# Expert-layer rows that carry their token number and gate, four weight buffers, and edge counting in numbered passes

## The diff under test

Token number (as 1250 minus the number, so that a zeroed slot is out of bounds) and gate become two words at the end of a token's row: the rows of `R2t` and of `scr_in1` are 770 words wide, the separate table, its scatter and its load are gone, and VectorE copies a block's two words out of the loaded block one block ahead. The output rows are stored as soon as each is done, no longer behind the scatter. Expert weights have four buffers, two of them loaded behind the scatter and the stores. In the counting, passes carry running numbers; a pass is signalled once, not in halves, the four low-part tiles are built in one instruction, and the edge columns for them are stored in another order. The windows stand behind projection rows 0 to 6; rows 7 to 9 are emptied by VectorE between the steps of the minimum. `max1` of head 0 stands behind h1 row 1, no longer row 5, and the first three exponentials of each attention layer are ordered anew among the h1 rows.

```diff
-PROJ_WINDOWS = (1, 2, 4, 5, 7, 8, 9)
+PROJ_WINDOWS = tuple(range(NW - 18))
...
-            if h == 0 and t == T // 2:
+            if h == 0 and t == 1:
...
+        M1 = R2t[:, :].rearrange("p (t d) -> p t d", t=T)
...
-        scr_in1 = nc.dram_tensor("scr_in1", ((MAXB + 1) * BLK, D), F32).ap()
-        scr_meta1 = nc.dram_tensor("scr_meta1", ((MAXB + 1) * BLK, 2), F32).ap()
+        scr_in1 = nc.dram_tensor("scr_in1", ((MAXB + 1) * BLK, D + 2), F32).ap()
...
-        FW = [CTt[:, 4608 * i:4608 * i + 4608] for i in range(2)]
+        FW = [CTt[:, 0:4608], CTt[:, 4608:9216], RTt[:, 0:4608], R1t[:, 0:4608]]
...
-            sp.wait_ge(sem("zeros_set"), 2)
-            load(scr_meta1.rearrange("(p r) two -> p (r two)", p=128), no_token, "slots_zeroed")
-            sp.wait_ge(sem("scattered1"), 16 * T)
+            for t in range(T):
+                sp.wait_ge(sem("m1_rows"), t + 1)
+                sp.dma_start(out[t * TP:(t + 1) * TP, :], R1[0:TP, t, :]).then_inc(sem("out_stored"), 16)
+            sp.wait_ge(sem("scattered1"), 16 * (T - 1))
+            sp.wait_ge(sem("block_stored"), 16)
             load(xb, scr_in1[0:BLK, :], "in_xb")
-            sp.wait_ge(sem("m1_rows"), T)
-            for t in range(T):
-                sp.dma_start(out[t * TP:(t + 1) * TP, :], R1[0:TP, t, :]).then_inc(sem("out_stored"), 16)
-            sp.wait_ge(sem("scattered2"), 16 * (T - 1))
-            sp.wait_ge(sem("block_stored"), 16)
-            with nc.allow_non_contiguous_dma(reason="two words per slot"):
-                load(block_meta.rearrange("p (b two) -> p b two", two=2), scr_meta1.rearrange("(b p) two -> p b two", p=BLK), "in_meta")
             blocks = sp.value_load(first_i[0:1, E1:E1 + 1], min_val=E1, max_val=MAXB)
             with sp.Fori(1, blocks + 1) as b:
                 sp.wait_ge(sem("block_turned"), b)
+                sp.wait_ge(sem("meta_kept"), b)
...
-                packed = pe.value_load(trow_i[0:1, w:w + 1], min_val=0, max_val=2 ** 31 - 1)
-                g0, g1, base = pe.snap(packed & 127), pe.snap((packed >> 7) & 127), pe.snap(packed >> 16)
+                n0 = pe.value_load(pass_i[0:1, w:w + 1], min_val=FIRST, max_val=FIRST + NG * NW)
+                n1 = pe.value_load(pass_i[0:1, w + 1:w + 2], min_val=FIRST, max_val=FIRST + NG * NW)
                 nc.tensor.matmul(ps[0:TP, 0:500], zero16[0:TP, 0:TP], iota16[0:TP, 0:500], start=True, stop=False)
-                with pe.Fori(g0, g1) as g:
-                    half0 = pe.snap(base + g * 2)
-                    slot = pe.snap(half0 & 7)
-                    for half in range(2):
-                        pe.wait_ge(sem("onehots_ready"), half0 + (half + 1))
-                        for q in range(2 * half, 2 * half + 2):
-                            ins = nc.tensor.matmul(ps[0:TP, 0:500], lo_ring[0:TP, bass.ds(slot * 252 + 126 * q, TP)],
-                                                   key_ring[0:TP, bass.ds(slot * 1000 + 500 * q, 500)], start=False, stop=False)
-                        ins.then_inc(sem("onehots_used"), 1)
+                with pe.Fori(n0, n1) as n:
+                    pe.wait_ge(sem("onehots_ready"), n)
+                    slot = pe.snap(n & (RING - 1))
+                    for q in range(4):
+                        ins = nc.tensor.matmul(ps[0:TP, 0:500], lo_ring[0:TP, bass.ds(slot * 504 + 126 * q, TP)],
+                                               key_ring[0:TP, bass.ds(slot * 2000 + 500 * q, 500)], start=False, stop=False)
+                    ins.then_inc(sem("onehots_used"), 1)
...
-            for t in range(T // 2):
-                mask(2 * t)
-                mask(2 * t + 1)
+            for t in range(T):
+                mask(t)
+            for t in range(3):
                 h1_high(0, t)
...
-            for q in range(LEAD):
-                if q:
-                    high_part(q - 1)
-                lines(q)
-                exponential(q)
-                h1_high(0, T - LEAD + q)
+            lines(0)
+            lines(1)
+            exponential(0)
+            h1_high(0, 3)
+            h1_high(0, 4)
+            exponential(1)
+            high_part(0)
+            h1_high(0, 5)
+            h1_high(0, 6)
+            lines(2)
+            high_part(1)
+            exponential(2)
+            for t in range(7, T):
+                h1_high(0, t)
...
-                g.indirect_dma_start(scr_in1, bass.IndirectOffsetOnAxis(ap=slot1[0:TP, t:t + 1], axis=0), R2[0:TP, t, :], None,
-                                     bounds_check=MAXB * BLK - 1, oob_is_err=False).then_inc(sem("scattered1"), 16)
-            pool.wait_ge(sem("slots1"), 2)
-            pool.wait_ge(sem("slots_zeroed"), 48)
-            for t in range(T):
-                g.indirect_dma_start(scr_meta1, bass.IndirectOffsetOnAxis(ap=slot1[0:TP, t:t + 1], axis=0), meta[0:TP, t, :], None,
-                                     bounds_check=MAXB * BLK - 1, oob_is_err=False).then_inc(sem("scattered2" if t + 1 < T else "block_stored"), 16)
+                g.indirect_dma_start(scr_in1, bass.IndirectOffsetOnAxis(ap=slot1[0:TP, t:t + 1], axis=0), M1[0:TP, t, :], None,
+                                     bounds_check=MAXB * BLK - 1, oob_is_err=False).then_inc(sem("scattered1" if t + 1 < T else "block_stored"), 16)
+            pool.dma_start(w1E[2], kchunks(F1w[2])).then_inc(sem("in_fe2"), 16)
+            pool.dma_start(w2E[2], kchunks(F2w[2])).then_inc(sem("in_fe2"), 16)
             do(g.tensor_tensor(tick[:, 1:2], tick[:, 0:1], tick[:, 0:1], ALU.add), sem("ticks"))
             do.settle()
             pool.wait_ge(sem("out_stored"), 16 * T)
+            pool.dma_start(w1E[3], kchunks(F1w[3])).then_inc(sem("in_fe3"), 16)
+            pool.dma_start(w2E[3], kchunks(F2w[3])).then_inc(sem("in_fe3"), 16)
...
-                if e + 2 < E1:
-                    pool.dma_start(w1E[e % 2], kchunks(F1w[e + 2])).then_inc(sem(f"in_fe{e % 2}"), 16)
-                    pool.dma_start(w2E[e % 2], kchunks(F2w[e + 2])).then_inc(sem(f"in_fe{e % 2}"), 16)
+                if e + 4 < E1:
+                    pool.dma_start(w1E[e % 4], kchunks(F1w[e + 4])).then_inc(sem(f"in_fe{e % 4}"), 16)
+                    pool.dma_start(w2E[e % 4], kchunks(F2w[e + 4])).then_inc(sem(f"in_fe{e % 4}"), 16)
...
-                packed = v.value_load(trow_i[0:1, w:w + 1], min_val=0, max_val=2 ** 31 - 1)
-                g0, g1, base = v.snap(packed & 127), v.snap((packed >> 7) & 127), v.snap(packed >> 16)
+                g0 = v.value_load(from_i[0:1, w:w + 1], min_val=0, max_val=NG - 1)
+                g1 = v.value_load(upto_i[0:1, w:w + 1], min_val=1, max_val=NG)
+                shift = v.value_load(shift_i[0:1, w:w + 1], min_val=1, max_val=FIRST + NG * NW)
                 with v.Fori(g0, g1) as g:
-                    half0 = v.snap(base + g * 2)
-                    slot = v.snap(half0 & 7)
-                    for half in range(2):
-                        v.wait_ge(sem("onehots_used"), half0 + (half + 1))
-                        for q in range(2 * half, 2 * half + 2):
-                            V.tensor_scalar(lo_ring[0:TP, bass.ds(slot * 252 + 126 * q, TP)], iota16[0:TP, 0:TP], lo_cols[0:TP, bass.ds(g + NG * q, 1)], None, ALU.is_equal)
-                            ins = V.tensor_scalar(key_ring[0:TP, bass.ds(slot * 1000 + 500 * q, 500)], iota16[0:TP, 0:500], key_cols[0:TP, bass.ds(g + NG * q, 1)],
-                                                  -float(WIN * T * w), ALU.subtract, ALU.is_equal)
-                        ins.then_inc(sem("onehots_ready"), 1)
+                    n = v.snap(g + shift)
+                    v.wait_ge(sem("onehots_used"), n)
+                    slot = v.snap(n & (RING - 1))
+                    for q in range(QG):
+                        V.tensor_scalar(key_ring[0:TP, bass.ds(slot * 2000 + 500 * q, 500)], iota16[0:TP, 0:500], key_cols[0:TP, bass.ds(g + NG * q, 1)],
+                                        -float(WIN * T * w), ALU.subtract, ALU.is_equal)
+                    V.tensor_tensor(lo_ring[0:TP, bass.ds(slot * 504, 504)].rearrange("p (q n) -> p q n", q=QG)[:, :, 0:TP],
+                                    iota16[0:TP, 0:TP].unsqueeze(1).to_broadcast([TP, QG, TP]),
+                                    lo_cols[0:TP, bass.ds(g * QG, QG)].unsqueeze(2).to_broadcast([TP, QG, TP]), ALU.is_equal).then_inc(sem("onehots_ready"), 1)
...
+            def proj_rows(t):
+
+                v.wait_ge(sem(f"in_x{t}"), 32)
+                for i in range(2):
+                    filled(v, "proj", t, i)
+                    o = xt[t][0:TP, i * HALF:(i + 1) * HALF]
+                    do(V.tensor_tensor(o, o, bank("proj", t, i)[0:TP, 0:HALF], ALU.add), freed("proj", t, i))
+
+            for w in range(18, NW):
+                window(w)
+                if w > 18:
+                    proj_rows(w - 19)
+            proj_rows(NW - 19)
+            v.wait_ge(sem("window_emptied"), NW)
+            for t in range(T):
```

(123 more changed lines are left out.)

57 lines of the change are left out of this document (23 added, 34 removed).

## What the kernel has to compute

```python
# layer 0, graph attention: edges enter as (src, dst) plus one loop per node
e = leaky_relu(as_n[src] + ad_n[dst], 0.2)
e_max = segment_max(e, dst)             # maximum over a node's neighbours
ex = exp(e - e_max[dst])
alpha = ex / segment_sum(ex, dst)
out = segment_sum(alpha[:, :, None] * h[src], dst)
...
# layer 0, mixer: out @ W_proj + b_proj, added to x
...
# layer 1, experts (E=8, D=768, F=384): each token goes to its best expert
probs = softmax(x @ Wg); e = argmax(probs); gate = max(probs)
y = gate * (relu(x @ W1[e] + b1[e]) @ W2[e] + b2[e])
```

## Baseline

| | before |
|---|---|
| median of the timed runs | 2461.36 us |
| profiled execution | 2466.09 us, span 2464.4 us, mean granted clock 0.903 |
| busy: PE, DVE, ACT, POOL | 1987.9, 1360.6, 785.4, 795.4 us |
| 135 to 560 us (mixer with counting) | PE 357.3 and DVE 290.8 of 425 us |
| 560 to 610 us (end of the projection) | PE 48.5 of 50 us |
| 610 to 660, 660 to 700 us (minimum, first coefficients) | PE 40.2 of 50, 24.1 of 40 us, granted clock 0.94 and 0.77 |
| 2243 to 2270 us (scatter of the tokens) | PE 0, DMA engines 61% busy |
| 2270 to 2305 us | PE 8.1 of 35 us, granted clock 0.60 |
| 2305 to 2409 us (blocks) | PE 94.2 of 104 us |
| POOL's ticks, one per block | 2315.1, 2324.3, ..., 2406.4, then 2427.3, 2436.4, 2445.6, 2454.7 us |

### One profiled run, no edit

One profiled execution on the slowest core, in us unless ns is written; L12 is line 12 of the kernel. 1 busy time (PEld: TensorE's weight loads), 2 busy tenths in 40 slices (PEclk: granted clock), 3 DMA queues, 4 the chain that ended last, 5 costly groups with the idle time before them and its releaser, 6 DMA issues.

```text
span 2464.4 us, 36868 instructions
## 1 busy us (share of the span) xinstructions
PE 1987.9 (81%) x13300; PEld 1519.2 (62%) x13300; DVE 1360.6 (55%) x2755; ACT 785.4 (32%) x1611; POOL 795.4 (32%) x736
## 2 busy tenths in 40 slices
PE   4968887899768988988976588578589999792696
PEld 3734554566457677677665477535478888682475
DVE  5587567766598577577278655611683134661011
ACT  2442223201565365365254452410340001220111
POOL 3551002100665366365244253220223401503131
PEclk9989999999889999999988799587799999895898
DMA  6210000021500000000100130386402200015464
GB/s 191 82 39 27 14 14 20 11 82 51 199 14 7 26 14 14 26 14 14 33 1 1 46 94 18 103 326 273 101 26 65 61 4 1 1 49 161 138 182 122
DMA packets 83056, 164.08 MB, mean 67 GB/s; under 512 B 21897, under 2 KB 50217, under 8 KB 78811
## 3 DMA queue, kind: packets, MB, share of 16 engines
q1 hardware_dynamic: 69867, 129.16, 15.8%
q0 software_dynamic: 13040, 32.87, 5.0%
HBM read 130.79 MB, written 34.66 MB: 67 GB/s over the span
## 4 chain that ended last, share of the span: by engine, by line
PE 50%; DVE 22%; issue 12%; ACT 5%; DMA 5%; POOL 2%; SPq 1%; DVEq 1%; POOLq 0%; ACTq 0%
PE bank L655 13%; PE bank L657 13%; PE bank L656 13%; PE bank L651 5%; PE bank L740 3%; DVE WK L1653 3%; DVE WK L1840 3%; DVE WK L1846 2%; DVE R1t L1864 2%; DVE WK L1868 2%; DMA R1t<-scr_xm 2%; ACT WK L1231 2%; PE bank L684 2%; ACT WK L1239 1%; DVE WK L1866 1%
## 5 line engine op out<-in xcount | busy, mean ns | idle before, releaser
L1502 POOL TENSOR_TENSOR WK<-WK 125x250 f32<-125x250 f32 x225 | 165.2, 734 | 280.7 <-DVE WK L1846 267.0
L655 PE MATMUL bank<-WK 125*128 125x250 f16 x800 | 228.8, 286 | 10.5 <-issue 10.5
L656 PE MATMUL bank<-WK 125*128 125x250 f16 x800 | 226.9, 284 | 0.0
L657 PE MATMUL bank<-WK 125*128 125x250 f16 x800 | 226.1, 283 | 0.0
L1505 POOL TENSOR_TENSOR WK<-WK 125x1250 f16<-125x1250 f32 x50 | 143.1, 2861 | 67.5 <-ACT WK L1214 67.5
L1734 DVE TENSOR_SCALAR CTt<-CTt 125x125 f16 x416 | 124.7, 300 | 67.6 <-issue 37.2
L1735 DVE TENSOR_SCALAR R1t<-CTt,MISC 125x500 f16 x416 | 150.6, 362 | 0.0
L655 PE MATMUL bank<-CTt,RTt 128*125 128x384 f16 x360 | 120.8, 335 | 23.7 <-DVE RTt L1651 23.7
L1840 DVE SCALAR_TENSOR_TENSOR WK<-WK,MISC 125x1250 f32<-125x1250 f32 x50 | 110.6, 2212 | 52.9 <-ACT WK L1231 52.8
L740 PE MATMUL bank<-R1t,CTt 125*125 x416 | 107.1, 396 | 33.1 <-DVE R1t L1735 26.8
L1239 ACT ACTIVATE WK<-WK,MISC 125x250 f32<-125x250 f32 x250 | 103.9, 491 | 81.2 <-DVE WK L1840 81.2
(11 more groups left out here) (379 smaller groups left out, 5652.8 us busy)
## 6 DMA issues: line engine op xcount, KB each, us to landing
CTt<-in_L_ffn_W_dram POOLq DMA_DIRECT2D x16, 1152.0 KB, 10.9
WK<-in_L_ffn_wi_dram SPq DMA_DIRECT2D x10, 1152.0 KB, 9.1
WK<-in_L_ffn_wo_dram SPq DMA_DIRECT2D x10, 1152.0 KB, 11.7
R1t<-in_L_gnn_W_dram SPq DMA_DIRECT2D x64, 128.0 KB, 2.3
WK<-in_L_mix_W_qkv_dram SPq DMA_DIRECT2D x18, 384.0 KB, 3.8
scr_in<-CTt SPq DMA_DIRECT2D x1, 6912.0 KB, 30.1
WK<-in_L_mix_w_qkv_dram SPq DMA_DIRECT2D x18, 384.0 KB, 3.1
CTt<-in_L_gnn_W_dram SPq DMA_DIRECT2D x4, 1536.0 KB, 10.8
```

The costliest lines, as they stand in the source:

```text
L655: nc.tensor.matmul(o, lhsT[0], rhs[0], start=first, stop=False)
L656: nc.tensor.matmul(o, lhsT[0], rhs[1], start=False, stop=False)
L657: return nc.tensor.matmul(o, lhsT[1], rhs[0], start=False, stop=last)
L1502: do(g.tensor_tensor(S, U[0:TP, 0, :] if t == 1 else S, U[0:TP, t, :], ALU.add), sem("P_sums") if t == t0 + HT - 1 else None)
```

## Measured

Faster: a run takes 1.5% less time than it did.

The changed kernel takes 2426.16 us (median of 4 runs, 2423.22 to 2427.77) beside 2460.93 us (2459.34 to 2467.36) for the kernel before: 0.9852 of it, 95% interval 0.984 to 0.9864, or 35 us less. That is the forecast direction and inside the forecast range, near its upper edge; the forecast of 2395 us expected 66 us.

What follows compares the result with a forecast made beforehand. Three stretches with different limits were to gain 27 us (counting), 15 us (minimum and first coefficients) and 29 us (second expert layer), 71 us; with some given back, 2461 - 66 = 2395 us, range 2366 to 2430.

Steps and rivals of the forecast that it cites:

- within 20: Second expert layer: first tick 22 us earlier as the block load follows the scatter at once, less 2 us for contention.
- I take 27 us: Counting, to 608 us: gain on TensorE's path from cheaper one-hot passes, fewer waits and register steps, 27 us.
- 60 us less work on VectorE: Counting: a pass costs VectorE 2.0 us instead of 2.65 us, so 60 us of work go over 104 passes.
- The earlier minimum, 15 us: 608 to 700 us: projection rows cover most of the neighbour minimum, more h1 rows the first exponentials; 15 us gained.
- bank waits: Whole kernel: some of the summed 71 us is given back at such waits, leaving 66 us.
- The first tick 22 us after the scatter's end: Second expert layer: load about 3 us, transposes and both layers about 18, first tick near 2292 us, 22 us earlier.
- contention: Second expert layer: 2 us taken off the 31 us gain for the stores now beside the scatter.
- Four buffers, 9 us: Second expert layer: four buffers remove the 18.0 us step where 9.1 is usual, 9 us gained.
- The way to the other side: Counting stalls TensorE 0.7 us in each of 104 passes, transfer contention eats the tail's gain: 2475 us; slower given 0.03.

## Review

### Why the direction was right and the size was not

The kernel got faster by 35 us for the reasons that were named, but the forecast of 66 us was nearly twice that. Two stages carry the gain in about equal parts: the counting with its order, 20 us, and the second expert layer, 21 us. The counting passes, forecast at 27 us, brought 10, and that is the largest part of what is missing. Four parts were undone alone in the changed kernel, which takes 2426.2 us; the runs of these kernels spread over 4 to 14 us, so the stage is the surer number:

| undone alone | kernel, us | at its own stage, us | forecast for the part, us |
|---|---|---|---|
| numbered passes | 2436.2 | 10.0 | 27 |
| order around the first head | 2431.7 | 14.5 at the minimum, 10.3 behind the heads | 15 |
| four weight buffers | 2433.4 | 9.5 from first to last tick, less 2.4 before the first | 9 |
| output stores issued early, beside the scatter | 2434.6 | 8.3 from scatter to first tick | within 20 |

A tick is GpSimd's mark for each block of 128 tokens in the second expert layer. By the traces the counting with its order gives a lead of 20 us at the second attention layer, and the second expert layer another 21 us, 9.6 us up to its first tick and 11.8 us in its blocks. Of these 41 us about 3 are lost again in the stages between; the profiled executions differ by 38.5 us (spans of 2464.4 and 2425.9 us), the medians by 35 us.

- **"I take 27 us" for the counting passes: wrong, and the largest miss.** VectorE builds one-hot tiles and TensorE multiplies them. The step took 27 us, as much as TensorE's whole wait for VectorE's one-hots (26.8 us, of 33.1 us idle before the counting matmuls). The change left 19.7 us of that wait, because 12.4 us of it (before 8.4 us) are the wait for the first pass, in which four of VectorE's five instructions take 3.5 to 3.9 us each in place of 0.35 to 0.67 us. With the old passes put back the minimum started 9.9 us later and the kernel took 2436.2 us instead of 2426.2 us. So the passes bring 10 us: against that kernel the changed one has 9.3 us less idle time before the counting matmuls and 4.5 us less in them (105.2 to 100.7 us busy), and 3.8 us of new idle time ahead of the matmuls that open a window.
- **60 us less work on VectorE (2.65 us a pass before, 2.0 us after): the difference was right, both levels were too high.** The sum added mean durations (0.30 and 0.36 us) and guessed 0.6 us for the wide comparison that replaces four small ones; it took 0.674 us. The durations alone fell by 0.33 us a pass by medians, 34 us in all. But passes that follow each other without a stop start 2.28 us apart before and 1.63 us after, as 0.43 us of idle time between two passes is gone as well: 0.65 us, as forecast. That is luck, as the idle time stood in no sum, nor did it that successive instructions overlap. (0.65 us times 104 is 68 us, not 60.) VectorE's busy time fell by 24 us. What failed is the next step, how much of this lies on the path of TensorE.
- **The earlier minimum, 15 us: right at the minimum, then partly lost.** With the old order put back the minimum's transposes came 14.5 us later, and the last ones of the heads 10.3 us later. But from the minimum to the last of the heads the changed kernel needed 480.4 us and the kernel before 474.5 us. What takes it back is a transfer for a much later stage: the slots of the second expert layer are zeroed on the queue that also brings the second head's weights. GpSimd splits those weights before its next sum, so TensorE, now there earlier, waited 14.0 us for this sum. With the zero fill moved behind these weights the wait fell to 1.6 us, the stretch to 472.0 us and the kernel took 2420.2 us (2418.2 to 2424.4). The prediction allowed 5 us for "bank waits"; that the amount was about right is luck, as the reason was another.
- **Most of that loss, 5.0 of 5.9 us, comes with the wider rows, a cost that the prediction did not have.** With rows of 770 words the zero fill went in pieces of 1540 bytes, at 254 to 291 GB/s, and took 37.9 us instead of 30.1 us. In 1536-byte pieces, which then also start at multiples of 1536 bytes, it ran at 364 to 374 GB/s and the stretch took 475.4 us.
- **The first tick 22 us after the scatter's end (and 22 us, by its own figures 23, earlier than before): nearly right, in part by luck, but counted from a scatter that ends later.** The first tick came 23.9 us after the scatter had landed: 8.1 us for the first block's load, where 3 had been allowed, and 15.8 us from there, where about 18 had been. And the scatter took 38.6 us from its first issue to its landing instead of 26.5 us, where 2 us had been allowed for contention. With the stores put back behind it, its last transfer landed in 11.0 us instead of 25.0 us. Early stores still win: from scatter to first tick it takes 62.5 us, 70.8 us with them late, as the load of the second block then waits behind them, and 72.1 us in the kernel before. That is 9.6 us gained, not 20. Token and gate in the row, with no table of their own, were not undone alone; the 1.3 us between 72.1 and 70.8 us are what is left for them.
- **Four buffers, 9 us: the cause was right, the size about.** In the kernel before one tick followed the last by 20.9 us where 9.1 is usual; the prediction had read a step of 18.0 us. With two buffers in the changed kernel a step of 18.65 us came back, TensorE waited 7.1 us for weights and the blocks took 9.5 us longer. But the first tick came 2.4 us sooner, with fewer transfers behind the scatter, so the buffers bring 7.1 us in all. Against the kernel before the blocks took 11.8 us less (139.6 to 127.8 us).
- **The way to the other side, extra table reads and later passes that stall TensorE 0.7 us in each of 104 passes: not in that size.** The 3.8 us ahead of the windows' opening matmuls and the later start of the counting, from 135.9 to 142.6 us, are of this kind, and the gain of 10 us is net of both.

What stays open is the stretch from the second attention layer's minimum to the token scatter. Its program is nearly the same in the kernel before, the changed one and the six altered ones (the wait ahead of the normed rows, the place of the output stores and, in the kernel before alone, the order of the first exponentials differ), and it took between 843 and 852 us; most of the spread lies near 1590 to 1750 us, where the first expert layer's weights are loaded with the DMA engines up to 100% busy. So 9 us of difference between two kernels in total time can come from there, and the times of the whole kernel in the table above are to be read with that in mind. The 3 us lost there are within it and no cause is claimed for them.

### What to carry to other kernels

Before a wait is counted as gain, ask how much of it is at the start of a pipeline. Here that was 8.4 of 26.8 us, and with one signal for a whole pass it became 12.4 us; only the rest could go. When an engine arrives earlier, look at what the engines that serve it do in order at that time, and which queue their data come over: moving a bulk transfer that is needed late behind the loads that are needed soon gave 8.4 us of this stretch. Where two words are added to a row, look also at the fills and copies of that row's array; here pieces of the old size gave 5 us back.

### What was not expected of the hardware

- A zero fill from a broadcast tile ran at 364 to 374 GB/s in pieces of 1536 bytes and at 254 to 291 GB/s in pieces of 1540 bytes, 37.9 us instead of 30.1 us with 0.3% more bytes. The Trainium skill, "DMA: Bandwidth & Descriptors", section "How a descriptor splits into AXI transactions", says that a descriptor is cut at 256-byte boundaries, that the rest is a transaction of its own, and that one that starts off such a boundary costs more. The direction agrees with the trace. As an estimate from that page, 1536 bytes are 48 beats of 32 bytes and 1540 bytes at least 49 and at most about 56, up to 17% more. The trace shows 26% more time from issue to landing, of which a part is shared with the first fill, and a rate that is lower by a quarter or so (254 to 291 against 364 to 374 GB/s), so that rule alone is short of it.
- The scatter's rows of 3080 bytes did not cost anything that shows: with the stores out of the way its last transfer landed in 11.0 us, against 12.9 us with rows of 3072 bytes.
- Ten stores of 375 KB beside an indirect scatter more than doubled the time in which its last transfer landed, from 11.0 to 25.0 us, and issuing them early still paid.
- Four of the first five one-hot instructions on VectorE took 3.4 to 3.9 us each, and the same ones afterwards 0.25 to 0.67 us, before and after the change. No run here shows why.
- A pair of one-hot instructions of 0.25 and 0.34 us starts anew every 0.42 us, so the sum of durations is more than the time they take; what a pass costs is read from start to start.
